# First attention: score products on 96 stacked rows and on six rows of maxima

## The diff under test

The block borders move, so that no block touches more than two heads: 128, 103, 128 and 103 columns, and 128, 103 and 77 for four heads. A pair of heads has 32 rows, so that the three terms of a block fit under each other on 96 rows: `ks` holds k_hi, k_hi and k_lo of the pair, `qs` holds q_hi, q_lo and q_hi. One product of 96 rows is then the sum of the three; a second product, of the six rows of -1 and maxima, adds to it. Unit 0 keeps the three products.

[...] SyncE waits for the parts of the queries (`q_ls`) and for the scores of the unit three before; TensorE waits for the landing, on semaphores of `w_in`, whose later counts move accordingly. The wait for `mt_ok` moves behind the first product. `values` no longer widens a block of 52 columns to 128. The core of the diff:

```diff
+START = [NKEY * 3 * (j // 2) + P * (j % 2) for j in range(NW)]
+SIZE = [min(P, NKEY * (3 - j % 2) - P * (j % 2) + NKEY * (j % 2)) for j in range(NW)]
+HEAD = [3 * (j // 2) + j % 2 for j in range(NW)]
+assert SIZE == [128, 103, 128, 103]
+QRING = 3
...
         def width(u, j):
-            return min(P, HEADS_OF[u] * NKEY - P * j)
+            return min(SIZE[j], HEADS_OF[u] * NKEY - START[j])
...
+        def stacked(u):
+            return 16 * 3 * sum(BLOCKS_OF[i] for i in range(1, u + 1) if i % QRING == u % QRING)
...
+            def stack_keys(j):
+                at = slice(START[j], START[j] + SIZE[j])
+                for k, part in enumerate((k_hi, k_hi, k_lo)):
+                    sp.dma_start(ks[k * PAIR:(k + 1) * PAIR, :, j, 0:SIZE[j]].bitcast(f32), part[pair_rows(j), :, at].bitcast(f32)).then_inc(w_in[5], 16)
+            def stack_queries(u):
+                sp.wait_ge(q_ls, parts_done(u))
+                if u == 2 * HG - 1:
+                    sp.wait_ge(p_ls, 1)
+                if u > QRING:
+                    sp.wait_ge(s_mm, FIRST[u - QRING + 1])
+                for j in range(BLOCKS_OF[u]):
+                    for k, part in enumerate((q_hi, q_lo, q_hi)):
+                        sp.dma_start(qs[u % QRING][k * PAIR:(k + 1) * PAIR, j, :].bitcast(f32), part[pair_rows(j), slot_of(u), :].bitcast(f32)
+                                     ).then_inc(w_in[2 + u % QRING], 16)
+            sp.wait_ge(kv_hi, 1)
+            sp.wait_ge(kv_lo, 1)
+            for j in range(NW):
+                stack_keys(j)
+            for u in range(1, NU):
+                stack_queries(u)
+
             with sp.Fori(0, NG) as g:
                 sp.wait_ge(nb["xn"], g + 1)
...
             def scores(b):
...
+                out, cols = ps[0:w, b % 2, :], slice(START[j], START[j] + w)
+                if u >= 1:
+                    if j == 0:
+                        pe.wait_ge(w_in[2 + u % QRING], stacked(u))
+                    if b == FIRST[1]:
+                        pe.wait_ge(w_in[5], 16 * 3 * NW)
+                    mm(out, ks[:, bt, j, 0:w], qs[u % QRING][:, j, :], True, False)
+                    if j == 0:
+                        pe.wait_ge(mt_ok, u + 1)
+                    mm(out, k_hi[UK:UM, bt, cols], q_hi[UK:UM, slot_of(u), :], False, True).then_inc(s_mm, 1)
+                    return
                 if j == 0:
                     pe.wait_ge(q_ls, parts_done(u))
                     pe.wait_ge(mt_ok, u + 1)
-                out, cols = ps[0:w, b % 2, :], slice(P * j, P * j + w)
                 mm(out, k_hi[:, bt, cols], q_hi[:, slot_of(u), :], True, False)
                 mm(out, k_lo[:, bt, cols], q_hi[:, slot_of(u), :], False, False)
                 mm(out, k_hi[:, bt, cols], q_lo[:, slot_of(u), :], False, True).then_inc(s_mm, 1)
...
             def values(b):
...
-                w = w if w > P // 2 else P
```

More of the change, by code:

```diff
@@ L21 @@
 NW = -(-UW // P)
+PAIR = 2 * DH
+KS = 3 * PAIR
+START = [NKEY * 3 * (j // 2) + P * (j % 2) for j in range(NW)]
[3 more added lines that the diff above has]
+QRING = 3
 NU = NG * HG
@@ L143, in build_program @@
         tb_hi = sb("tb_hi", [P, 2, KC, GW], f32r)
+        stacked_rows = ExitStack()
+        qs1 = sb("qs1", [KS, NW, GW], f32r, stacked_rows)
+        stacked_rows.close()
         tn32 = sb("tn32", [P, 2, KC, GW])
@@ L219, in build_program @@
         q_hi, q_lo = sb("q_hi", [UM, 2 * HG, GW], f32r, a0), sb("q_lo", [UM, 2 * HG, GW], f32r, a0)
+        qs2 = sb("qs2", [KS, NW, GW], f32r, a0)
+        ks = sb("ks", [KS, BATCH, NW, P], f32r, a0)
         p32 = sb("p32", [P, 3, GW], f32, a0)
@@ L231, in build_program @@
         kpT = sb("kpT", [P, KC, BATCH * NKEY], f32, a0)
-        nege = sb("nege", [HU, UW], f32, a0)
         bd = sb("bd", [UK, UW], f32, a0)
         early = ExitStack()
+        nege = sb("nege", [HU, UW], f32, early)
         ctx_rep = sb("ctx_rep", [P, KC, BATCH, UW], f32, early)
@@ L240, in build_program @@
         a_lo = sb("a_lo", [P, 2, KC, GW], f32r, a0)
+        qs0 = sb("qs0", [KS, NW, GW], f32r, a0)
+        qs = [qs0, qs1, qs2]
         a0.close()
@@ L413, in width, with pair_rows, loaded @@
         def width(u, j):
-            return min(P, HEADS_OF[u] * NKEY - P * j)
+            return min(SIZE[j], HEADS_OF[u] * NKEY - START[j])
+        def pair_rows(j):
+            return slice(HEAD[j] * DH, HEAD[j] * DH + PAIR)
+        def stacked(u):
+            return 16 * 3 * sum(BLOCKS_OF[i] for i in range(1, u + 1) if i % QRING == u % QRING)
+        def loaded(t, b):
+            first = {2: stacked(NU - 3), 3: stacked(NU - 2), 4: stacked(NU - 1), 5: 16 * 3 * NW}
+            return first.get(b, 0) + 16 * (t + 1)
         def group(t, g):
@@ L683, in _ @@
             link(g.memset(rowm[:, :, :], 1.0))
[L684 to L687, removed]
+            rowm4 = rowm[:, :, :].rearrange("p (a b) h -> p a b h", b=2)
+            link(g.affine_select(out=rowm4, in_=rowm4, compare_op=ALU.is_ge, fill=0.0, base=0,
+                                 pattern=[[3 * NKEY, 2], [P, 2], [-NKEY, HU]], channel_multiplier=1))
+            g.affine_select(out=rowm4, in_=rowm4, compare_op=ALU.is_ge, fill=0.0, base=NKEY - 1,
+                            pattern=[[-3 * NKEY, 2], [-P, 2], [NKEY, HU]], channel_multiplier=-1).then_inc(const_ok, 1)
             pool.wait_ge(const_ok, 3)
@@ L1089, in w0_hi @@
             def w0_hi(t, b):
-                act.wait_ge(w_in[b], 16 * (t + 1))
+                act.wait_ge(w_in[b], loaded(t, b))
                 copy(w_hi[:, b, :], wr[:, b, :]).then_inc(f0["w_hi"], 1)
@@ L1458, in _ @@
             v.memset(zpad[:, :], 0.0)
-            v.memset(vraw[:, :, NW - 1, 0:UK], 0.0)
+            for j in range(1, NW, 2):
+                v.memset(vraw[:, :, j, 0:UK], 0.0)
             dve.wait_ge(const_ok, 2)
@@ L1475, in block_values @@
                 for j in range(NW):
-                    at, w = (b * NW + j) * DH, min(P, UW - P * j)
+                    at, w = (b * NW + j) * DH, SIZE[j]
                     v.tensor_tensor(vraw[0:w, b, j, 0:UK].rearrange("p (h d) -> p h d", d=DH),
@@ L2193, in block_rows @@
                 for j in range(NW):
-                    at, w = (b * NW + j) * DH, min(P, UW - P * j)
+                    at, w = (b * NW + j) * DH, SIZE[j]
                     for c in range(KC):
-                        ins = mm(ps[0:w, 4, at:at + DH], ctx_rep[:, c, b, P * j:P * j + w], wkv[:, c, DH:2 * DH],
+                        ins = mm(ps[0:w, 4, at:at + DH], ctx_rep[:, c, b, START[j]:START[j] + w], wkv[:, c, DH:2 * DH],
                                  c == 0, c == KC - 1)
```

## The program it belongs to

```python
c = jnp.concatenate([mem, kv], axis=1)          # mem = kv = ctx, 77 rows: every key is there twice
qh = (q @ w_q).reshape(B, L, 16, 16).transpose(0, 2, 1, 3)   # 16 heads of 16
kvp = c @ w_kv                                  # one key and one value of 16, shared by all heads
k, v = kvp[..., :16], kvp[..., 16:]
attn_prob = softmax(einsum('bhid,bjd->bhij', qh, k) / 4)
out = einsum('bhij,bjd->bhid', attn_prob, v)
x = x + out.transpose(0, 2, 1, 3).reshape(B, L, 256) @ w_concat
```

## Where the time went without the edit

| what | value |
|---|---|
| median of 3 runs | 743.98 us (740.53 to 744.17) |
| the profiled execution, whole time | 745.15 us |
| its span, first to last instruction | 743.4 us |
| TensorE busy | 699.7 us (94%), 4,989 products |
| VectorE, ScalarE, GpSimd busy | 560.6, 490.1, 337.4 us |
| first score product to last | 22.5 to 137.3 us |
| granted TensorE clock, mean | 0.988 of full speed |

### Its profile

The page is one execution under the profiler, slowest core; times in us unless marked ns, Lnnn a source line. Parts: engine busy times, 40 slices in busy tenths (PEclk is TensorE's granted clock), DMA queues, the critical chain, the costliest instruction groups (busy, mean ns, idle before and its releaser), DMA issues.

```text
span 743.4 us, 14230 instructions
## 1 busy us (share of the span) xinstructions
PE 699.7 (94%) x4989; PEld 623.0 (84%) x4989; DVE 560.6 (75%) x992; ACT 490.1 (66%) x847; POOL 337.4 (45%) x333
## 2 busy tenths in 40 slices
PE   6899999989989999999999999999989879999994
PEld 6676777678989989998999899998978638999984
DVE  5776755686968868886868786886878978788847
ACT  3377777645647767776767676776746956787841
POOL 6558777502043323333233323332234657778840
PEclk9899999999999999999999999999999999999998
DMA  5000002267657868885877886795465264555439
GB/s 195 1 2 1 0 1 86 86 211 274 230 151 233 290 182 257 234 288 181 253 208 234 257 264 206 235 287 174 139 171 232 71 214 121 154 160 155 151 115 325
DMA packets 58264, 130.64 MB, mean 176 GB/s; under 512 B 6705, under 2 KB 30258, under 8 KB 58194
## 3 DMA queue, kind: packets, MB, share of 16 engines
q1 hardware_dynamic: 46674, 109.09, 43.1%
q0 software_dynamic: 11232, 20.46, 12.4%
q10 hardware_dynamic: 288, 0.19, 0.1%
HBM read 106.90 MB, written 22.81 MB: 174 GB/s over the span
## 4 chain that ended last, share of the span: by engine, by line
PE 70%; DVE 14%; POOL 5%; issue 4%; ACT 4%; DMA 2%; DVEq 0%; ACTq 0%; SPq 0%; POOLq 0%
PE ps L365 63%; DVE w_lo L1411 4%; POOL p_lo L749 2%; ACT w_hi L913 2%; PE ps L2570 2%; DVE h_lo L1411 1%; DVE x_all L2131 1%; PE ps L2806 1%; PE ps L2527 1%; DMA xm_d<-xnb 1%; PE ps L2279 1%; DVE hf L1853 1%; PE ps L2648 1%; DMA x_all<-in_x 1%; POOL xnb L862 1%
## 5 line engine op out<-in xcount | busy, mean ns | idle before, releaser
L1411 DVE TENSOR_TENSOR w_lo<-wr,w_hi 128x1024 fp32r<-128x1024 f32 x144 | 175.2, 1222 | 26.8 <-ACT w_hi L913 26.2
L804 POOL DMA_INDIRECT x_d<-ye,sca x39 | 74.1, 1900 | 247.6 <-ACT ye L1106 202.1
L913 ACT ACTIVATE w_hi<-wr 128x1024 fp32r<-128x1024 f32 x144 | 150.6, 1050 | 3.0 <-PE ps L365 2.2
L365 PE MATMUL ps<-xe_hi,w_lo 128*128 128x256 f32 x488 | 138.0, 283 | 0.0
L365 PE MATMUL ps<-xe_hi,w_hi 128*128 128x256 f32 x480 | 137.6, 287 | 0.2 <-DVE xe_lo L1411 0.2
L365 PE MATMUL ps<-xe_lo,w_hi 128*128 128x256 f32 x480 | 136.0, 283 | 0.0
L365 PE MATMUL ps<-w_hi,h_hi 128*128 128x256 f32 x312 | 91.7, 294 | 4.0 <-DVE h_lo L1411 2.2
L365 PEld LDWEIGHTS ps<-xe_hi,w_hi 128*128 128x128 f32 x480 | 92.2, 192 | 3.0 <-DVE xe_lo L1411 3.0
L365 PEld LDWEIGHTS ps<-xe_hi,w_lo 128*128 128x128 f32 x488 | 93.8, 192 | 0.1
L365 PEld LDWEIGHTS ps<-xe_lo,w_hi 128*128 128x128 f32 x480 | 92.2, 192 | 0.0
L365 PE MATMUL ps<-w_lo,h_hi 128*128 128x256 f32 x312 | 89.0, 285 | 0.0
(11 more groups left out here) (391 smaller groups left out, 1758.2 us busy)
## 6 DMA issues: line engine op xcount, KB each, us to landing
wr<-in_w SPq DMA_DIRECT2D x144, 512.0 KB, 4.5
dr<-in_w1d SPq DMA_DIRECT2D x24, 256.0 KB, 3.0
xn_d<-xnb SPq DMA_DIRECT2D x8, 512.0 KB, 3.7
raw<-in_w1gu SPq DMA_DIRECT2D x8, 512.0 KB, 9.2
x_d<-x_all SPq DMA_DIRECT2D x4, 512.0 KB, 4.6
x_all<-x_d SPq DMA_DIRECT2D x4, 512.0 KB, 4.3
xm_d<-xnb SPq DMA_DIRECT2D x4, 512.0 KB, 4.0
xnb<-y_d SPq DMA_DIRECT2D x4, 512.0 KB, 5.2
```

Source lines behind the costliest of these rows:

```text
L365: return nc.tensor.matmul(out, w, x, start=start, stop=stop, skip_group_check=True)
L804: pool.indirect_dma_start(dst, bass.IndirectOffsetOnAxis(ap=sca[n][:, col + half:col + half + 1], axis=0), ye[:, t % 2, half, :], None, co ...
L913: return s.activation(o, i, ACT.Copy)
L1411: return v.tensor_tensor(o, a, b, ALU.subtract)
```

## Expected

TensorE was taken to bound the kernel, busy 28.57 of 30.30 us in a full group. Removed products -9.3, visits +14.4 and waits -2.8 gave +2.3 on a median of 743.98: 746.3 us, range 736.5 to 751.

## Measured

New time over old: 1.010, so slower.

The changed kernel takes 748.17 us (median of 7 executions, 746.30 to 755.88), the kernel before 741.18 on the same chip (7 executions, 739.78 to 744.31): ratio 1.010, 95% interval 1.0071 to 1.0129. The forecast was 746.3, against 743.98 before (the median of the first three of these seven executions): slower by 2.3. It became slower by 7.0, and the larger part of this is not in the step that the forecast argued about.

A forecast was written before the change was run, and what follows sets the result against it.

The forecast's parts named there:

- the step that the forecast argued about: TensorE's scores: cost of the second, six-row product, 0.36 us a visit from two emptyings and two open weight loads.
- The removed product and the visit: TensorE, 40 blocks: -9.3 us for one product of three, +14.4 for visits at 0.36; net +0.13 a block, +5.1 us.
- the first distance: TensorE, start of the 96-row product to start of the six-row one: 0.23 + 0.19 us expected, 0.23 if it fits in.
- Both bounds: TensorE's cost a block: -0.233 us if six rows go in like 52 columns, +0.13 with the full visit; upper taken.
- The first rival's case: Scores on TensorE: six rows fit in like 52 columns; 9.3 us gained, waits grow 2.1: -7.2, 736.8 us; chance 0.17.
- What the waits give back: TensorE's nine waits of `spread` for GpSimd's `wide`, 6.5 us in all, shrink by up to 0.31 each: 2.8 us back.
- Transfers: SyncE's 12 key and 120 query transfers, 0.47 us an issue, landing 2.2 to 4.3: hidden, cost nothing; units 1 and 3 tight.
- the bound of 123.8: SyncE's first store of `xn_d`, at 113.94 before: at most 9.9 us later behind 21 transfers, holding nothing up.
- The sum: Whole kernel: -9.3 for the product removed, +14.4 for 40 visits, -2.8 out of waits: +2.3 us.
- the carrying over of that sum to the median: Profiled execution of 745.15 us taken as 1.2 above the median of 743.98; +2.3 put on that median gives 746.3 us.
- The late rival: Transfers at 0.6 us, 4.3 to land: units 1 and 3 late by 1.3 and 1.6; +5.2, 749.2 us; chance 0.14.
- the prediction's own measure: Whole kernel: about 0.5% (3.7 us) can be told from no change; slower 0.31, within 0.49, faster 0.20.

The follow-up runs named there:

- the run with zeros: The change with the second product reading all 102 rows, zeros under 96 of them, in place of six rows: 739.59 us, 0.998 to the kernel before.
- with three products: The change with its transfers and waits kept, but every block scored by the three old products: 742.82 us, 1.002 to the kernel before.
- filled: Ten idle products of 512 columns put into TensorE's idle time at 26 and 30 us: in the change 748.07 us, in the kernel with zeros 739.88.
- unit 1 on the old scores: The change with unit 1 scored by the three old products, stacks and six rows from unit 2 on: 742.83 us, 1.003 to the kernel before.
- the kernel with six rows and no transfers: The change without stacks, transfers and their waits; blocks are one hi-by-hi product on 96 rows and the six rows: 747.15 us, 1.009 to the kernel before.
- the filled kernel with unit 1 on the old scores: The change with unit 1 on the three old products, plus ten idle products at 26 and 30 us: 742.98 us, 1.003 to the kernel before.
- the kernels with zeros: The change with its second product on 102 rows, 96 zero: alone 739.59 us, with ten idle products 739.88, also with unit 1 on old scores 739.36.
- one pair: The change, 7.0 us above the kernel before, against the same with unit 1 on three unstacked 96-row products and the six rows, 5.1 above (746.58 us).
- one product of 102 rows: Unit 1 on old scores; from unit 2 VectorE copies the maxima behind the stacked queries, six-row product gone: 745.94 us, 1.005 to the kernel before.

## Review

### Why the forecast was right about the visits and short of the time

*The removed product and the visit: right.* 0.35 us was measured for a visit, 0.36 forecast; net +0.12 a block for +0.13. That the first distance came out at 0.31 (0.42 forecast) and the third at 0.32 only moves the parts. Both bounds were real: with all 102 rows, the same second product does fit in. The first rival's case, -7.2 on the profiled execution, came out in the run with zeros as -5.8 (span 737.6 for 743.4), with the wait for `wide` grown by 2.7 (2.1 forecast); but the clocks of the two are 0.991 and 0.988, so a part of the 5.8 is the clock, and the medians are only 0.7 apart.

*What the waits give back: right.* 6.5 to 3.4 us is 3.1; forecast 2.8.

*Transfers: hidden but for one.* An issue takes 0.64 and not 0.47 us, and landing 2.0. So unit 1 is late by 0.58, where the rival had 1.3; unit 3 has no wait, where it had 1.6. The first `xn_d` goes out at 124.91, past the bound of 123.8, and holds nothing up.

*The sum: right against its own execution.* +2.3 forecast, +2.56 between the two profiled executions. This is not only the number: from the block that begins at 41.99 (43.12 in the change) to the last, at 136.87 (139.79), both at full clock, the change loses 96.67 - 94.88 = 1.8 us in 37 blocks, where the prediction has 37 x 0.13 - 2.8 = 2.0. Executions of like clock say the same: the two of the change at 0.985 took 748.17 and 748.83, 1.7 and 2.3 above the 746.5 of the kernel before there.

*The step that fell short* is the carrying over of that sum to the median: "The profiled execution took 745.15 (span 743.4), 1.2 above the median". The difference was taken as the same for both kernels, and the median from three executions, of which two were long. But the executions of the kernel before differ, 740.0 at 0.993 and more against 744.8 at 0.988 and 0.989, and the profiled one was of the rarer, longer kind. So 748.17 - 741.18 = 7.0 is made of three parts: 2.56 between the profiled executions, 745.15 - 741.18 = 4.0 by which the profiled one of before stood above its median, and 748.17 - 747.71 = 0.46. The stretch of 1.2 GHz was in the prediction's rows, but as a part of the stage that both kernels have. A mean of 0.988 should have raised the question whether every execution has it. That 746.3 is only 1.9 short of 748.17 is partly luck: its base was 2.8 too high. By the prediction's own measure the change is slower by more than 0.5%, which it gave 0.31, and not within it, which it gave 0.49. The late rival had in it "at a slow clock after the first stall up to 752"; the stall came out at 0.58 and the clock is low in all seven executions, but that the one makes the other is not shown.

*What stays open* is why the change has a low clock in every execution. The wait at unit 1 goes with it: of the 49 executions of kernels that have the wait (the change, with zeros, with three products, filled) two have 0.992 or more, of the 36 with unit 1 on the old scores 13, and of the kernel before 63 of 104. But it is not the only way into a stretch of 1.2 GHz: the kernel before has one in some executions, the kernel with six rows and no transfers has 0.983 to 0.986, the filled kernel with unit 1 on the old scores has one at 34 us, and the kernels with zeros fall in other places. How much of the some 5 us that unit 1 on the old scores gives back is the wait (3.8 by one pair, roughly) and how much the visits in that place wasn't settled.

### What to carry to other kernels

A product on very few rows between products on many costs both ways, here 0.35 us beside its stream, more than the product it saved; keep the height, with zeros if need be. Before a profiled execution is the base of a sum, put its time and granted clock beside those of other executions, since a stretch at 1.2 GHz may be in this one only. And ask of every shortened engine what the holes do: with one product of 102 rows a block, 17 us of TensorE's work went, its new waits were for VectorE, its granted clock fell, and the kernel became 4.4 us slower.

### What had not been expected of the hardware

The granted clock of one and the same kernel differs from execution to execution: 0.985 to 0.996 in 104 executions of the kernel before, in steps, with 739.0 to 746.6 us. The Trainium skill, "TensorE: Matmul & The Clock Gate", Part 1, says that the gate runs free of the kernel's start, so that one kernel's executions come out differently. These executions do differ; no run here shows that this is why.

Less work on TensorE can go with a lower clock: the kernel with one product of 102 rows has 0.982 to 0.986 in each of its twelve executions, the kernel before 0.985 to 0.996.

An issue of a 64 KB transfer from one part of SBUF to another mostly took SyncE 0.59 to 0.60 us, and 0.64 from start to start, against 0.42 to 0.52 for those of the earlier trace rows.
